# A 3 MB store that is issued from ScalarE's DMA queue instead of SyncE's, in the first stage of an attention and convolution kernel

## The chip, the cores and the metric

The kernel runs on one core of a Trainium2 chip. The core has TensorE (PE, matrix multiplies; PEld is its weight load), VectorE (DVE), ScalarE (ACT), GpSimd (POOL) and SyncE (SP), each with its own list of instructions, and 16 DMA engines that move data between the memory in the chip's package (HBM) and the on-core memory (SBUF). Engines wait for each other on semaphores; a DMA raises its semaphore by 16 when it has landed. DMAs are issued here from SyncE; ScalarE can issue them too. The metric is the device time of one execution in microseconds. Before the change it was 1502.47 us, the median of 3 runs (1499.99 to 1504.12).

## The reference

The input `x` is 8 images of 128 channels and 64 by 64 pixels, in float32. Two blocks are computed. The first is an attention within each image row (64 queries, 64 keys):

```
q, k, v = x·wq + bq, x·wk + bk, x·wv + bv          (per pixel, over channels)
attn = softmax(q·k / sqrt(128))                    (over the keys of the same row)
x1 = x + (attn·v) * Wp
```

The second is a linear attention over all pixels of an image, on the projection and on a convolved copy of it, followed by a projection and a batch normalisation with fixed statistics:

```
qkv = w_qkv · x1                                   (384 channels)
dw  = depthwise 5x5 convolution of qkv
agg = per group of 8 channels, w_pw · dw
ms  = [qkv, agg], in heads of 8: q = relu, k = relu, v with a column of ones
kv  = sum over pixels of k·v ;  out = q·kv ;  att = out / (its last column + 1e-15)
result = x1 + batchnorm(w_proj · att)
```

## The kernel before

The kernel has a short preparation and three stages. The first stage (`phase_a`) computes the row attention, `x1`, the projection `qkv` and the first sums of the linear attention. The second (`phase_b`) reads `qkv` back by channel and does the convolution. The third (`phase_c`) computes the output. `x1` and `qkv` go through HBM between the stages.

In the first stage the 32768 pixels are cut into 64 steps of 512 pixels, and four steps make a set, so there are 16 sets (0 to 15). The loop over sets has four steps written out (`slot(it, j)`, j from 0 to 3), and each engine runs its own copy of the loop, some steps out of phase with the work: in slot number a, attention scores are computed for step a, `x1` for step a - 1, and the projection for step a - 2. What one engine makes and another uses is guarded by a semaphore; there is no other order.

The parts that the change and the prediction touch are these.

- SyncE, per slot: waits until `x1` of an earlier step is ready, stores it (256 KB, L288), and loads `x` two steps ahead (256 KB, L106). In the third slot of a set (j = 2) it also stores the projection of the set before, 3 MB, in one DMA of 48 groups of 128 partitions of 128 numbers (L123). It waits first until both copying engines are done with that set (L294, L295) and until the store before has landed (L297).
- TensorE, per slot: three matmuls for the scores' left side `y` (L344), values (L352), two transposes of the probabilities (L360), half of the projection (`project`, L331), scores (L375), the attention's output (L383), sums for the linear attention (L395), the other half of the projection.
- ScalarE, per slot: `y` out of the accumulator (L443), the transposed probabilities out of it (L448), the upper half of `x` in the reduced format that the multiplies use (L433, which waits for the load of `x`), a tile of the projection out (L418, L426, L421), the exponential (L457), the upper half of `x1` (L463), another tile of the projection out.
- VectorE, per slot: values out (L518), a tile of the projection out, row maxima and shifts (L523, L527), `x1` (L535), row sums and probabilities (L540 to L546), another tile out.
- GpSimd, per slot: the lower halves of `x` (L484) and of `x1` (L493).

A tile of the projection is written to `raw_stage`, which has two halves for even and odd sets. Before the first tiles of a set, ScalarE and VectorE wait until the store of the set two before has landed (L415, `raw_stored`).

The store of the last set is cut up differently: three small pieces (one head of each of q, k and v) at the end of the stage, and the rest after the second stage's first load. That load (L637) waits for the fifteen large stores (L662).

Of the kernel before, what the change touches and what calls it, by code (L numbers as in the profile page):

```python
# [44 lines left out]
SET_TILES = 16  # L45
SETS = TILES // SET_TILES
UNROLL = SET_TILES // STEP_TILES
# [3 lines left out]
HEADS = C // D  # L51
KINDS = 3
GROUPS = KINDS * HEADS
# [29 lines left out]
def back(it, j, lag, unroll):  # L83

    return it - (lag - j + unroll - 1) // unroll, (j - lag) % unroll


def within(i, n):

    return not isinstance(i, int) or 0 <= i < n  # L90


def past(n, least):

    return not isinstance(n, int) or n >= least
# [8 lines left out]
def load_x(sp, args, keep, it, j):  # L104

    sp.dma_start(keep["x_in"][:, j, :], args["x"][bass.ds(it // 2, 1), :, bass.ds(it % 2 * UNROLL * STEP + j * STEP, STEP)]  # L106
                 .rearrange("a c t -> (a c) t")).then_inc(keep["x_loaded"][j], 16)


def load_taps(sp, args, keep, h, s):  # L110


    for first in range(0, P, QUADRANT):
        left, right = max(0, TAPS_FIRST - (first + QUADRANT - 1)), min(3 * P, TAPS_END - first)
        sp.dma_start(keep["hankel"][s][first:first + QUADRANT, :, left:right],
                     bass.AP(args["taps"].tensor, (s * HEADS + h) * D * TAPS_ROW + first + left,
                             [[1, QUADRANT], [TAPS_ROW, D], [1, right - left]])).then_inc(keep["taps_loaded"][s], 16)


def store_raw(sp, keep, raw_dram, it, first, end, stored):  # L120

    src = keep["stage"][:, bass.ds(it % 2 * STAGE, STAGE)].rearrange("p (g t) -> p g t", g=GROUPS)
    sp.dma_start(raw_dram[first:end, :, bass.ds(it * SET_TILES * D, SET_TILES * D)].rearrange("g p t -> p g t"),  # L123
                 src[:, first:end, :]).then_inc(stored, 16)
# [107 lines left out]
def phase_a(nc, args, keep, raw_dram, x1_dram):  # L232
    with ExitStack() as ctx:
# [6 lines left out]
        def sem(name):  # L240
            return ctx.enter_context(nc.semaphore(name))
# [24 lines left out]
        raw_stored = keep["raw_stored"]  # L266
# [9 lines left out]
        qkv_mm, even_out, odd_out = sem("qkv_mm"), sem("even_out"), sem("odd_out")  # L276
# [3 lines left out]
        @block.sync  # L280
        def _(sp):
            def slot(it, j):
                n = UNROLL * it + j
                ic, jc = back(it, j, 2, UNROLL)
                if within(ic, SETS):

                    sp.wait_ge(x1_done, n - 1)
                    sp.dma_start(x1_dram[bass.ds(n - 2, 1), :, :].rearrange("a c t -> (a c) t"), x1[:, jc, :]).then_inc(x1_stored[jc], 16)  # L288
                il, jl = back(it, j, -2, UNROLL)
                if within(il, SETS):  # L290
                    load_x(sp, args, keep, il, jl)
                if j == 2 and past(it, 1):

                    sp.wait_ge(even_out, SET_TILES // 2 * it)  # L294
                    sp.wait_ge(odd_out, SET_TILES // 2 * it)  # L295
                    if past(it, 2):
                        sp.wait_ge(raw_stored, 16 * (it - 1))  # L297
                    if within(it, SETS):
                        store_raw(sp, keep, raw_dram, it - 1, 0, GROUPS, raw_stored)
                    else:  # L300

                        for s in range(KINDS):
                            store_raw(sp, keep, raw_dram, SETS - 1, s * HEADS, s * HEADS + 1, keep["head_stored"][s])


            for s in range(2):
                load_taps(sp, args, keep, 0, s)
            for j in range(UNROLL):
                slot(0, j)
            with sp.Fori(1, SETS - 1) as it:  # L310
                for j in range(UNROLL):
                    slot(it, j)
            for j in range(UNROLL):
                slot(SETS - 1, j)
            for j in range(UNROLL):
                slot(SETS, j)
            for j in range(UNROLL):
                sp.wait_ge(x1_stored[j], 16 * SETS)
# [90 lines left out]
        def tile_out(eng, copy, relu, c, ic, jc, t, done):  # L409

            eng.wait_ge(qkv_mm, STEP_TILES * c + t + 1)
            if t < 2 and past(c, 2):
                eng.wait_ge(kv_mm, c - 1)
            if t < 2 and jc == 0 and past(ic, 2):
                eng.wait_ge(raw_stored, 16 * (ic - 1))  # L415
            src = ps_qkv[t % 2]
            at = ic % 2 * STAGE
            copy(stage[:, bass.ds(at, STAGE)].rearrange("p (g t d) -> p g t d", g=GROUPS, d=D)[:, :, STEP_TILES * jc + t, :],  # L418
                 src[:, 0:QKV].rearrange("p (g d) -> p g d", d=D))
            relu(k1[:, jc % 2, t, :], src[:, C:2 * C])  # L420
            copy(v1[:, jc % 2, t, :, 0:QUADRANT], src[:, 2 * C:3 * C].rearrange("p (g e) -> p g e", e=QUADRANT)).then_inc(done, 1)  # L421

        @block.scalar
        def _(act):
            def relu(out, src):
                return act.activation(out, src, ACT.Relu)  # L426

            def x_upper(it, j):
                a = UNROLL * it + j
                act.wait_ge(x_loaded[j], 16 * (it + 1))  # L430
                if past(a, 2):
                    act.wait_ge(y_mm, a - 1)
                act.copy(x_hi[:, j % 2, :], x_in[:, j, :]).then_inc(x_hi_done, 1)  # L433

            def slot(it, j):
                a = UNROLL * it + j
                (ia, ja), (ib, jb), (ic, jc) = (back(it, j, lag, UNROLL) for lag in (-1, 1, 2))
                b, c = a - 1, a - 2
                if within(it, SETS):
                    act.wait_ge(y_mm, a + 1)  # L440
                    if past(a, 2):
                        act.wait_ge(s_mm, a - 1)
                    act.activation(y[:, j % 2, :], ps_y[:], ACT.Identity, bias=keep["key_bias"][:, 0:1]).then_inc(y_out, 1)  # L443
                if within(ib, SETS):
                    act.wait_ge(pt_mm, b + 1)
                    if past(b, 1):
                        act.wait_ge(o_mm, b)
                    act.copy(probs_t[:], ps_pt[:]).then_inc(pt_out, 1)  # L448
                if within(ia, SETS):
                    x_upper(ia, ja)  # L450
                if within(ic, SETS):
                    tile_out(act, act.copy, relu, c, ic, jc, 0, even_out)
                if within(it, SETS):
                    act.wait_ge(shift_done, a + 1)
                    if past(a, 1):
                        act.wait_ge(probs_done, a)
                    act.activation(ps_s[:, :, W:2 * W], shifted[:], ACT.Exp, scale=SCALE).then_inc(exp_done, 1)  # L457
                if within(ib, SETS):
                    act.wait_ge(x1_done, b + 1)
                    if past(b, 2):  # L460

                        act.wait_ge(qkv_mm, STEP_TILES * (b - 1))
                    act.copy(x1_hi[:, jb % 2, :], x1[:, jb, :]).then_inc(x1_hi_done, 1)  # L463
                if within(ic, SETS):
                    tile_out(act, act.copy, relu, c, ic, jc, 2, even_out)

            x_upper(0, 0)
            for j in range(UNROLL):
                slot(0, j)
            with act.Fori(1, SETS - 1) as it:  # L470
                for j in range(UNROLL):
                    slot(it, j)
            for j in range(UNROLL):
                slot(SETS - 1, j)
            for j in range(2):
                slot(SETS, j)
# [854 lines left out]
```

## Time and profile before

| | |
|---|---|
| median of 3 runs | 1502.47 us |
| the profiled execution | 1500.59 us |
| its span in the trace | 1498.7 us |
| mean granted clock of TensorE | 0.983 |
| TensorE busy | 1386.4 us (93%) |
| VectorE busy | 1240.9 us (83%) |
| ScalarE busy | 953.0 us (64%) |
| GpSimd busy | 488.1 us (33%) |
| moved by DMA | 259.80 MB |

The first stage runs from about 10 to 446 us of the span, the second to about 1180 us, the third to the end. The times in the rows below are microseconds from the start of the span; "SPq" is SyncE's queue of instructions that issue DMAs, and a duration there is that of the issue, not of the transfer. In brackets stands how long an engine was idle before an instruction and what ended that.

### The profile page before, as it was taken

The page shows a single profiled execution, that of the slowest core. Times are in us where ns is not written, and L with a number is a line of the kernel's source. Part 1 is how long each engine was busy: PE and PEld are TensorE (multiplying, and loading weights), DVE is VectorE, ACT ScalarE, POOL GpSimd, SP SyncE. Part 2 cuts the span into 40 slices and gives each one's busy share as a digit, 9 for nine tenths or more (in the row PEclk, how much of TensorE's full clock was granted, in tenths as well). Part 3 has the DMA queues.
Part 4 walks back from the last instruction along what each step waited for, and adds up shares of the span by engine and source line. Part 5 has one row for each costly group of instructions (what it writes and reads, how often), then busy time and mean ns, then how long its engine had stood idle before and what let it go on. Part 6 is the DMA issues. An engine that isn't in the chain of part 4 may idle for free. (4 is left out here: it accounts for less than half of the span.)

```text
span 1498.7 us, 40713 instructions
## 1 busy us (share of the span) xinstructions
PE 1386.4 (93%) x14071; PEld 1276.6 (85%) x14071; DVE 1240.9 (83%) x2480; ACT 953.0 (64%) x1671; POOL 488.1 (33%) x375
## 2 busy tenths in 40 slices
PE   5999998999977999999999999999999899999998
PEld 4788887878767999888999988899998799999997
DVE  4777777877767999999999999999997666767665
ACT  3666665666655668666766866676684466666664
POOL 3343433443331111110011111011110477777775
PEclk8999999999988999999999999999999899999999
DMA  5557576676749866677866667776662454555552
GB/s 131 174 169 226 178 222 192 198 218 184 225 136 271 200 154 166 173 193 193 195 167 162 160 175 193 194 184 174 162 163 62 150 162 157 166 156 159 163 157 73
DMA packets 265759, 259.80 MB, mean 173 GB/s; under 512 B 13440, under 2 KB 226688, under 8 KB 259584
## 3 DMA queue, kind: packets, MB, share of 16 engines
q1 hardware_dynamic: 265728, 259.40, 63.3%
q8 instruction: 17, 0.28, 0.1%
q14 instruction: 14, 0.11, 0.0%
HBM read 158.69 MB, written 100.66 MB: 173 GB/s over the span
## 5 line engine op out<-in xcount | busy, mean ns | idle before, releaser
L725 PE MATMUL ps_dw<-raw_hi,hankel_hi 128*128 128x256 f32 x1152 | 348.1, 302 | 23.7 <-DVE raw_lo L890 9.9
L727 PE MATMUL ps_dw<-raw_hi,hankel_lo 128*128 128x256 f32 x1152 | 332.1, 288 | 0.0
L726 PE MATMUL ps_dw<-raw_lo,hankel_hi 128*128 128x256 f32 x1152 | 331.7, 288 | 0.0
L725 PEld LDWEIGHTS ps_dw<-raw_hi,hankel_hi 128*128 128x128 f32 x1152 | 220.9, 192 | 33.2 <-issue 33.2
L890 DVE TENSOR_TENSOR raw_lo<-raw_stage,raw_hi 128x256 fp32r<-128x256 f32 x384 | 233.1, 650 | 13.0 <-ACT raw_hi L828 8.2
L828 ACT CAST raw_hi<-raw_stage 128x512 fp32r<-128x512 f32 x192 | 228.5, 1190 | 10.3 <-DMA raw_stage<-raw_qkv 10.3
L726 PEld LDWEIGHTS ps_dw<-raw_lo,hankel_hi 128*128 128x128 f32 x1152 | 220.9, 192 | 0.0
L727 PEld LDWEIGHTS ps_dw<-raw_hi,hankel_lo 128*128 128x128 f32 x1152 | 220.4, 191 | 0.0
L886 DVE TENSOR_TENSOR hankel_lo<-hankel,hankel_hi 128x768 fp32r<-128x768 f32 x192 | 185.2, 965 | 8.1 <-ACT hankel_hi L823 8.0
L1172 POOL TENSOR_TENSOR att_t_lo<-att_t,att_t_hi 128x1024 fp32r<-128x1024 f32 x64 | 151.6, 2369 | 87.7 <-ACT att_t_hi L1145 87.7
L823 ACT CAST hankel_hi<-hankel 128x768 fp32r<-128x768 f32 x192 | 161.3, 841 | 4.8 <-DVE dw_v L960 3.8
L1140 ACT COPY att_t<-ps_t 128x512 f32<-128x512 f32 x128 | 68.9, 591 | 114.0 <-PE ps_t L1100 114.0
L687 POOL TENSOR_TENSOR hankel<-hankel,consts 128x192 f32<-128x192 f32 x48 | 40.4, 842 | 290.1 <-DMA hankel<-in_taps 283.4
L418 DVE COPY raw_stage<-ps_qkv 128x384 f32 (+1 forms) x128 | 70.9, 554 | 70.4 <-PE ps_qkv L333 69.3
L331 PE MATMUL ps_qkv<-wqkv_hi,x_hi 128*128 128x384 f32 x256 | 100.6, 393 | 30.6 <-ACT v L421 22.3
L484 POOL TENSOR_TENSOR x_lo<-x_in,x_hi 128x512 fp32r<-128x512 f32 x64 | 81.8, 1279 | 139.2 <-ACT x_hi L433 139.2
L493 POOL TENSOR_TENSOR x_lo<-x,x_hi 128x512 fp32r<-128x512 f32 x64 | 81.7, 1277 | 130.1 <-ACT x_hi L463 130.1
L1091 PE MATMUL ps_n<-kv_and_ksum,q 128*128 (+1 forms) x512 | 105.8, 288 | 2.1 <-DVE att L1215 1.2
L1091 PE MATMUL ps_n<-kv_and_ksum,raw_stage 128*128 (+1 forms) x512 | 105.6, 288 | 0.0
L836 ACT CAST dw_t_hi<-ps_tr 128x512 fp32r<-128x512 f32 x64 | 37.4, 584 | 106.2 <-PE ps_tr L744 106.2
L1215 DVE TENSOR_TENSOR att<-ps_n,den_inv 128x256 f32<-128x256 f32 x256 | 90.8, 417 | 2.9
L1091 PEld LDWEIGHTS ps_n<-kv_and_ksum,q 128*128 128x128 f32 x512 | 84.8, 192 | 9.2 <-ACT q L1132 2.9
(146 smaller groups left out, 3389.6 us busy)
## 6 DMA issues: line engine op xcount, KB each, us to landing
raw_stage<-raw_qkv SPq DMA_DIRECT2D x48, 1024.0 KB, 8.9
raw_qkv<-raw_stage SPq DMA_DIRECT2D x15, 3072.0 KB, 12.7
hankel<-in_taps SPq DMA_DIRECT2D x96, 292.0 KB, 5.9
hankel<-in_taps SPq DMA_DIRECT2D x96, 290.0 KB, 6.6
x_in<-in_x SPq DMA_DIRECT2D x64, 256.0 KB, 3.7
x_steps<-x SPq DMA_DIRECT2D x64, 256.0 KB, 2.2
q_aggregated<-raw_stage SPq DMA_DIRECT2D x256, 64.0 KB, 2.0
raw_stage<-q_aggregated SPq DMA_DIRECT2D x64, 256.0 KB, 3.4
```

The lines of the kernel that those rows point to most:

```text
L331: pe.matmul(ps_qkv[i][:, 0:QKV], x1_hi[:, jc % 2, at], keep["wqkv_hi"][:], start=True, stop=False)
L484: pool.tensor_tensor(x_lo[:, j % 2, :], x_in[:, j, :], x_hi[:, j % 2, :].bitcast(F32), ALU.subtract).then_inc(x_lo_done, 1)
L725: pe.matmul(out, hankel_hi[k][:, c, at], raw_hi[k][:, c, :, tiles], start=m == 0, stop=False)
L726: pe.matmul(out, hankel_hi[k][:, c, at], raw_lo[k][:, c, :, tiles], start=False, stop=False)
L727: mm = pe.matmul(out, hankel_lo[k][:, c, at], raw_hi[k][:, c, :, tiles], start=False, stop=m == 2)
L823: act.copy(hankel_hi[k][:], hankel[s][:, 2 * k:2 * k + 2, :]).then_inc(taps_hi_done, 1)
L828: act.copy(raw_hi[k][:, :, :, 1:1 + BATCH_TILES], raw[s][:, :, 2 * k:2 * k + 2].rearrange("p (b t) c -> p c b t", b=B)).then_inc(raw_hi_do ...
L886: dve.tensor_tensor(hankel_lo[k][:], hankel[s][:, 2 * k:2 * k + 2, :], hankel_hi[k][:].bitcast(F32), ALU.subtract).then_inc(taps_lo_done, 1)
L890: sub = dve.tensor_tensor(raw_lo[k][:, c, :, 1:1 + BATCH_TILES], raw[s][:, :, 2 * k + c].rearrange("p (b t) -> p b t", b=B), raw_hi[k][:, ...
L1091: mm = pe.matmul(ps_n[:, t, s * NUM:(s + 1) * NUM], q, nums[:, s, bass.ds(bn_ * NUM, NUM)], start=True, stop=True)
L1172: pool.tensor_tensor(att_lo[:, jt % 2], att_t[:, jt % 2], att_hi[:, jt % 2].bitcast(F32), ALU.subtract).then_inc(att_lo_done, 1)
L1215: dve.tensor_tensor(att[:, jn % 2, t].rearrange("p s (h e) -> p s h e", e=D), src[:, t, :, 0:C].rearrange("p s (h e) -> p s h e", e=D), sp ...
```

## The change

SyncE no longer issues the 3 MB stores of sets 0 to 14. ScalarE issues them, each at the end of the fourth slot (j = 3) of the following set, after its last copy there, with the same three waits. SyncE keeps the loads of `x`, the stores of `x1`, and the three small stores of the last set, ahead of which it no longer waits for the store before. On ScalarE the first two sets are written out instead of one, since the third wait begins with the second store, and its loop runs over sets 2 to 14.

```diff
@@ SyncE, slot(it, j)
-                if j == 2 and past(it, 1):
-
-                    sp.wait_ge(even_out, SET_TILES // 2 * it)
-                    sp.wait_ge(odd_out, SET_TILES // 2 * it)
-                    if past(it, 2):
-                        sp.wait_ge(raw_stored, 16 * (it - 1))
-                    if within(it, SETS):
-                        store_raw(sp, keep, raw_dram, it - 1, 0, GROUPS, raw_stored)
-                    else:
-
-                        for s in range(KINDS):
-                            store_raw(sp, keep, raw_dram, SETS - 1, s * HEADS, s * HEADS + 1, keep["head_stored"][s])
+                if j == 2 and not within(it, SETS):
+
+                    sp.wait_ge(even_out, SET_TILES // 2 * SETS)
+                    sp.wait_ge(odd_out, SET_TILES // 2 * SETS)
+                    for s in range(KINDS):
+                        store_raw(sp, keep, raw_dram, SETS - 1, s * HEADS, s * HEADS + 1, keep["head_stored"][s])
@@ ScalarE, end of slot(it, j), after the tile of line 465
+                if j == 3 and past(it, 1) and within(it, SETS):
+
+                    act.wait_ge(even_out, SET_TILES // 2 * it)
+                    act.wait_ge(odd_out, SET_TILES // 2 * it)
+                    if past(it, 2):
+                        act.wait_ge(raw_stored, 16 * (it - 1))
+                    store_raw(act, keep, raw_dram, it - 1, 0, GROUPS, raw_stored)
@@ ScalarE, the loop over sets
-            for j in range(UNROLL):
-                slot(0, j)
-            with act.Fori(1, SETS - 1) as it:
+            for it in range(2):
+                for j in range(UNROLL):
+                    slot(it, j)
+            with act.Fori(2, SETS - 1) as it:
```

The new lines are six fewer on SyncE, so L418 of the kernel before is L412 after, and so on down to ScalarE's part. In SyncE's loop, the third slot, with the instructions that go marked by a minus (ISA and REGISTER_ALU rows are waits and address arithmetic):

```order
 L106 ISA x2
 L106 DMA x_in<-in_x 128x512
-L294 REGISTER_ALU
-L297 ISA
-L123 ISA
-L123 DMA raw_qkv<-raw_stage 128x48x128
 L287 REGISTER_ALU
 L288 ISA
```

The store and its waits stood between a load of `x` and the next slot's store of `x1`; nothing stands there now. On ScalarE the end of the loop's fourth slot and what follows it, before:

```order
L418 COPY raw_stage<-ps_qkv 128x48x8
L426 ACTIVATE k<-ps_qkv 128x128
L421 COPY v<-ps_qkv 128x4x32
L470 REGISTER_ALU
L470 COMPARE_AND_BRANCH
L443 ACTIVATE y<-ps_y,key_bias 128x512
L448 COPY probs_t<-ps_po 128x256
```

And the same place now:

```order
L412 COPY raw_stage<-ps_qkv 128x48x8
L420 ACTIVATE k<-ps_qkv 128x128
L415 COPY v<-ps_qkv 128x4x32
L462 REGISTER_ALU
L123 ISA
L123 DMA raw_qkv<-raw_stage 128x48x128
L472 REGISTER_ALU
L472 COMPARE_AND_BRANCH
L437 ACTIVATE y<-ps_y,key_bias 128x512
L442 COPY probs_t<-ps_po 128x256
```

The store stands between the slot's last copy and the next slot's `y`. In program order it has moved from the middle of a set's third slot to the end of its fourth.

## Rows read from the trace of the kernel before

**Rows 1.** A stretch: PE, PEld, DVE, ACT, POOL busy us, clock, DMA share, GB/s.

```profile
60.00:420.00 360.00, 331.30 (x5776) 289.64 (x5774) 276.68 (x799) 220.04 (x605) 140.62 (x110) 0.99 0.66 201
```

**Rows 2.** Waits in 0 to 480 us: who waited for whom, us, times, longest.

```profile
ACT x_hi L433 <- DMA x_in<-in_x: 45.3, 15, 5.2
...
PE ps_qkv L331 <- ACT v L421: 22.3, 14, 2.1
```

**Rows 3.** SyncE's queue in the first stage: start us, us, line, DMA issued.

```profile
56.95 0.41 SPq L123 DMA_DIRECT2D raw_qkv<-raw_stage  x1
...
187.94 0.39 SPq L123 DMA_DIRECT2D raw_qkv<-raw_stage  x1
192.05 5.46 SPq L288 DMA_DIRECT2D x_steps<-x  x1
197.75 1.04 SPq L106 DMA_DIRECT2D x_in<-in_x  x1
...
422.98 0.39 SPq L123 DMA_DIRECT2D raw_qkv<-raw_stage  x1
```

**Rows 4.** Timeline, steps around 200 us: start, us, engine, line, [idle before <-releaser].

```profile
187.27 0.28 DVE L421 COPY v<-ps_qkv 128x128 f32<-128x128 f32 x1
...
193.13 0.71 ACT L443 ACTIVATE y<-ps_y,key_bias 128x512 f32<-128x512 f32 x1
...
194.03 0.44 PE L331 MATMUL ps_qkv<-wqkv_hi,x_hi 128*128 128x384 f32 x1 [0.20 <-POOL x_lo L493]
...
194.13 0.62 ACT L433 CAST x_hi<-x_in 128x512 fp32r<-128x512 f32 x1
...
195.49 0.56 DVE L418 COPY raw_stage<-ps_qkv 128x384 f32 x1 [0.98 <-PE ps_qkv L333]
...
199.12 0.27 ACT L421 COPY v<-ps_qkv 128x128 f32<-128x128 f32 x1
199.26 0.71 ACT L443 ACTIVATE y<-ps_y,key_bias 128x512 f32<-128x512 f32 x1
...
200.06 0.37 ACT L448 COPY probs_t<-ps_po 128x256 f32<-128x256 f32 x1
...
201.38 0.69 PE L375 MATMUL ps_s<-x_in,y 128*64 128x64 f32 x16
...
203.69 0.62 ACT L433 CAST x_hi<-x_in 128x512 fp32r<-128x512 f32 x1 [3.26 <-DMA x_in<-in_x]
...
205.08 0.44 PE L331 MATMUL ps_qkv<-wqkv_hi,x_hi 128*128 128x384 f32 x1 [2.00 <-ACT v L421]
...
207.15 0.69 ACT L443 ACTIVATE y<-ps_y,key_bias 128x512 f32<-128x512 f32 x1 [0.32 <-PE ps_y L346]
```

**Rows 5.** Stretches of 1 us around 200 us, columns as in rows 1.

```profile
192.00:193.00 1.00, 1.00 (x9) 0.86 (x8) 0.93 (x6) 1.00 (x4) 0.38 (x1) 1.00 0.97 290
...
205.00:206.00 1.00, 0.92 (x5) 0.92 (x6) 0.60 (x2) 0.85 (x3) 0.74 (x2) 1.00 0.67 254
206.00:207.00 1.00, 1.00 (x7) 0.86 (x6) 0.88 (x2) 0.82 (x3) 1.00 (x1) 1.00 0.91 209
207.00:208.00 1.00, 1.00 (x12) 1.00 (x10) 0.50 (x3) 0.69 (x1) 0.21 (x1) 1.00 0.20 61
```

**Rows 6.** DMA issues of the page: count, KB each, median us to landing.

```profile
raw_qkv<-raw_stage SPq DMA_DIRECT2D x15, 3072.0 KB, 12.7
...
x_in<-in_x SPq DMA_DIRECT2D x64, 256.0 KB, 3.7
```

**Rows 7.** End of the first stage: timeline, SyncE's queue, and one wait.

```profile
434.49 0.27 ACT L421 COPY v<-ps_qkv 128x128 f32<-128x128 f32 x1
...
445.24 1.60 SPq L123 DMA_DIRECT2D raw_qkv<-raw_stage  x3
447.49 0.34 SPq L637 DMA_DIRECT2D raw_stage<-raw_qkv  x1
...
PE ps_dw L725 <- DVE raw_lo L890: 9.9, 1, 9.9
```

## The prediction

> **What bounds the kernel now.** I read the stretch table first. Over the regular part of the first stage (60 to 420 us) TensorE is busy 331.3 of 360 us at a granted clock of 0.99 of 2.4 GHz, ScalarE only 220.0 [rows 1]. So TensorE sets the pace, and what can be won there is its idle time. The waits come next: ScalarE waited 15 times, 45.3 us in all, at the cast of x (L433) for the load of x to land, and TensorE waited 14 times, 22.3 us in all, at the projection (L331) for ScalarE's copy of v (L421) [rows 2]. There are fifteen large stores in this stage, one per set from set 0 to set 14, so the two counts point at the store.
>
> The queue of SyncE shows how. The 3 MB store is issued at 187.94 in 0.39 us. The next transfer, a store of x1, is tried at 192.05 and its issue is held for 5.46 us. The load of x behind it is issued at 197.75 and takes 1.04 us more [rows 3]. In the timeline the cast that needs this load starts at 203.69, after 3.26 us of idle ScalarE; the copies behind it are late, and TensorE stands 2.00 us before its projection at 205.08 [rows 4]. The y activations (L443), one per step, mark the pace: 193.13, 199.26, 207.15. A clean step is 6.13 us, the one with the late load 7.89 [rows 4]. Over the stage, the first store at 56.95 and the fifteenth at 422.98 are 14 sets apart, 26.15 us a set [rows 3]; four clean steps are 24.5. That is 1.6 us lost per set.
>
> **What is removed.** SyncE no longer issues the store, so the load of x is no longer queued behind it. If the load then comes as it does in the other steps (3.7 us to landing [rows 6]), every one of the 15 stalls goes. Its price is TensorE's own row: 22.3 us [rows 2]. The other way to count, 15 sets of 1.63 us, gives 24.4; I take 22.3 and keep 24.4 as the far end. SyncE's two waits in the loop on the projection's copies go too, and cost nothing either way: the queue waited there for copies already due.
>
> **What is added on ScalarE.** The store now stands behind the last copy of the set's fourth step (L421, 199.12 to 199.39 in the set shown [rows 4]), where SyncE issued it after the second step. Both engines' copies that it waits for were made in the second step, so its three waits are met. The price is the issue itself. On SyncE 0.39 us passed between the end of VectorE's copy that released it (187.27 plus 0.28) and the issue, and the issue took 0.39 [rows 3, 4]. So ScalarE's next instruction, y at 199.26, comes up to 0.8 us late, and so does its copy of the transposed probabilities (L448), from 200.06 to 200.86, done 0.37 later at 201.23. TensorE needs that at 201.38 [rows 4]. The issue just fits under TensorE's projection matmuls: zero. Were it as long as the held issues on SyncE (1.04 us, nearest row above), the copy would be 0.5 us too late, 7 us in 15 sets. No row shows a DMA issued from ScalarE; nearest is the 0.39 us of the same store into an empty queue, and ScalarE's queue is empty each time. I take zero, with 0 to +7 kept.
>
> **What becomes late next.** The stage buffer has two halves. Set k+2 writes the half that the store of set k reads, and both copying engines wait for that store at the set's first step (L415). Before, the store was issued nearly two steps earlier and landed after 12.7 us [rows 6] with 13 us to spare. Now it does not. With the set shown: the issue comes between 199.39 and 199.78; I take 199.6. VectorE's first copy into the half stands at 195.49 in the step that begins with y at 193.13; the one that needs the store is three steps later, so 195.49 + 3 x 6.13 = 213.9 [rows 4]. That leaves 14.3 us for a transfer that took 12.7 alone. But in its flight SyncE now issues x transfers, which before queued up behind it. One pair (a store of x1 and a load of x, 256 KB each) is issued near 204.4, in the middle; a second near 210.5, near the end. During the store the DMA engines are 0.97 busy, at 290 GB/s; a pair by itself used 0.67 + 0.91 + 0.20 = 1.8 us of them [rows 5]. So the first pair delays the store by 1.8 us, and the second, which meets only its last two microseconds, by something between nothing and 1.8. With 0.7 the landing is 199.6 + 12.7 + 1.8 + 0.7 = 214.8, 0.9 us after VectorE wants it. If the pairs hid wholly in the store's gaps the lateness would be zero (the store would be 1.6 us early); with both pairs counted in full it is 2.0.
>
> VectorE passes such a delay on. It is busy from that copy to the end of its step, and its x1 leads over ScalarE's cast and GpSimd's subtraction to TensorE's first projection, which already waits 0.20 us for GpSimd at 194.03 [rows 4]. So 0.9 us late is 0.9 us of the step. Fourteen sets (2 to 15) make this wait: 14 x 0.9 = 12.6 us, with 0 to 28 as bounds.
>
> One rule of the Trainium skill speaks against hoping for more: the page "DMA: Bandwidth & Descriptors", section "Issuing engines are not separate DMA queues", says that transfers from different issuing engines share the same 16 DMA engines and interleave, and that a second issuer saves only issue time. The 0.97 agrees with it: a second queue adds no room. By that rule the pairs' 3.6 us would all be paid, the 2.0 us end.
>
> **The end of the stage.** The second stage's first load waits for all fifteen stores (L662). Before, that load went out at 447.49, with the last big store long landed [rows 7]. Now that store leaves after ScalarE's copy at 434.49 (plus 0.27, plus 0.2), at 434.96, and alone lands at 447.7; one 256 KB store of x1 and the three small stores issued at 445.24 [rows 7] add about 1 us. That makes 448.7, so the load is 1.2 us late, and TensorE's start hangs on it: it waited 9.9 us for what is made from that load [rows 7]. Plus 1.2, between 0 and 3.
>
> **The sum.** -22.3 + 0 + 12.6 + 1.2 = -8.5 us against the profiled execution, 1500.59 us (span 1498.7, the rest outside it): 1492.1. The median of the runs, 1502.47, is 1.9 above it, so 1494. The lateness at which nothing is won is (22.3 - 1.2) / 14 = 1.5 us a set.
>
> **Rivals.** (a) The store arrives in time. For it: 14.3 us against 12.7, and loads may fill gaps. Then -22.3 + 1.2 = -21.1: 1481.
>
> (b) SyncE stays held: its transfers wait for the big store although that is in another queue, so the change does not do what it says. For it: the hold of 5.46 us came at the next issue, not at the store's own, so something beyond SyncE's instruction was full [rows 3]; nothing shows whether another queue shares it. Then the load comes as late after the store as before: the cast started 203.69 - 187.94 = 15.75 us after the issue. From 199.6 that is 215.35, where the cast of that step is due at 194.13 + 18.4 = 212.5 [rows 4]: 2.8 us late instead of 3.26. A lateness of 3.26 cost 1.76, so 1.5 is absorbed and 1.3 paid; the pairs follow the store, which lands in time. 15 x 1.3 = 19.5, so -22.3 + 19.5 + 1.2 = -1.6: 1501. The same page, "Queues, rings and completion order", says that SyncE and ScalarE have separate rings but no descriptor generator of their own, which would be this mechanism, and that an engine alternates between rings packet by packet, which would be the forecast.
>
> (c) Slower: the store overruns by both pairs. The wait at L415 is 2.0 us or more per set, decided from the 1.5 us above: 28 + 1.2 - 22.3 = +6.9, so 1509. For it: the 1.8 us of a pair twice, and a busy share that leaves no gap. Against: the second pair comes when little of the store is left.
>
> **How the numbers follow.** Forecast 0.42, (a) 0.18, (b) 0.18, (c) 0.22. The range reaches from (a) to just beyond (c), 1480 to 1511; the forecast's own is 1488 to 1500. A measurement of this kernel tells about 0.3% (4.5 us) from no change. Faster by more: all of (a), 0.32 of the forecast, 0.03 of (b): 0.53. Same: 0.09 of the forecast, 0.13 of (b), 0.03 of (c): 0.25. Slower: the rest, 0.22.
>
> **What would show it.** ScalarE's wait for the load of x at L433 gone from the waits; in its place waits of ScalarE and VectorE at L418 for the store to land, about 14 of them, near 1 us; the store's landing near 15 us instead of 12.7; SyncE's issues of x1 and x all at 0.35 us, none at 5. Fifteen issues of the store from ScalarE at 0.39 us, with no idle behind them. Wrong would be: long issues on SyncE still (then b), no wait at L418 (then a), waits there of 2 us (then c), or ScalarE standing still while the store is being issued.

## The result, and the profile after

The changed kernel takes 1484.28 us, median of 4 runs (1483.25 to 1485.62), where the kernel before takes 1501.23, median of 4 runs (1499.36 to 1504.12). The ratio is 0.9886 [0.9866, 0.9905], 17 us less. The profiled execution of after took 1483.25 us (span 1480.9), 17.3 less than that of before. The forecast was 8.5 less; the time lies in its range, 3 us above rival (a).

ScalarE's part stands six lines higher in the new kernel (L443 is L437, L418 is L412, L421 is L415, L433 is L427), and the second stage two lower (L637 is L639). The stretch of [rows 1] after the change:

```profile
60.00:420.00 360.00, 345.73 (x6063) 299.40 (x6062) 286.32 (x839) 229.76 (x634) 145.63 (x114) 1.00 0.69 207
```

TensorE is busy 345.7 us where it was 331.3, and the clock, which averaged 0.99, is now 1.00. The waits that answer to [rows 2], again in 0 to 480 us:

```profile
DVE raw_stage L412 <- DMA raw_qkv<-raw_stage: 8.3, 5, 2.0
...
ACT raw_stage L412 <- DMA raw_qkv<-raw_stage: 6.4, 7, 1.5
...
ACT x_hi L427 <- DMA x_in<-in_x: 4.7, 1, 4.7
...
PEld ps_qkv L325 <- ACT v L415: 3.8, 5, 0.9
```

The wait of the cast for `x`, 45.3 us in 15 times, is down to one at the start of the kernel. That one was there before too (5.23 us at the third cast, at 26.04, ahead of the first large store), so fourteen of the fifteen waits belonged to the store. At the projection TensorE's matmuls no longer wait for ScalarE's copy of v; only its weight loads still do, 5 times. In their place VectorE waited 5 times and ScalarE 7 times for the store to land, where the prediction looked for about 14 times near 1 us. ScalarE's timeline over the place where the store is issued (start, duration, idle before):

```profile
186.21 0.71 ACT L437 ACTIVATE y<-ps_y,key_bias 128x512 f32<-128x512 f32 x1
...
191.65 0.47 ACT L412 COPY raw_stage<-ps_qkv 128x384 f32 x1
191.67 0.39 ACTq L123 DMA_DIRECT2D raw_qkv<-raw_stage  x1
192.01 0.28 ACT L420 ACTIVATE k<-ps_qkv 128x128 f32<-128x128 f32 x1
192.19 0.27 ACT L415 COPY v<-ps_qkv 128x128 f32<-128x128 f32 x1
192.58 0.69 ACT L437 ACTIVATE y<-ps_y,key_bias 128x512 f32<-128x512 f32 x1
...
198.63 0.71 ACT L437 ACTIVATE y<-ps_y,key_bias 128x512 f32<-128x512 f32 x1
...
207.29 0.48 ACT L412 COPY raw_stage<-ps_qkv 128x384 f32 x1 [0.86 <-DMA raw_qkv<-raw_stage]
```

The row to look at is the second one of the middle group. In the program the issue stands behind the copies of L412, L420 and L415. In the trace it starts at 191.67, 0.02 us after the first of them began and 0.8 before the last ended (192.19 plus 0.27). The queue that issues DMAs runs ahead of the engine's arithmetic, as far as its waits are met. The next `y` comes 6.37 us after the one before, and the one behind that 6.05 later: the 0.2 us that the issue costs are made up in one step. The last row shows the new wait, three steps later.

SyncE's queue in the same stretch, and at the end of the stage (answering to [rows 3] and [rows 7]):

```profile
191.27 0.35 SPq L288 DMA_DIRECT2D x_steps<-x  x1
192.01 0.34 SPq L106 DMA_DIRECT2D x_in<-in_x  x1
197.56 0.35 SPq L288 DMA_DIRECT2D x_steps<-x  x1
198.15 0.94 SPq L106 DMA_DIRECT2D x_in<-in_x  x1
203.67 0.35 SPq L288 DMA_DIRECT2D x_steps<-x  x1
...
426.25 1.99 SPq L123 DMA_DIRECT2D raw_qkv<-raw_stage  x3
429.75 0.34 SPq L639 DMA_DIRECT2D raw_stage<-raw_qkv  x1
```

No issue is held. The store is in flight from 191.67 to about 207, and the stores of `x1` go out in 0.35 us all the while; the one held issue of before was 5.46. The load that goes out beside the store, at 198.15, takes 0.94 to issue and 7.2 us to land. The page's rows that answer to [rows 6] have the large store at 14.7 us instead of 12.7 and the median load of `x` at 4.4 instead of 3.7:

```profile
raw_qkv<-raw_stage ACTq DMA_DIRECT2D x15, 3072.0 KB, 14.7
...
x_in<-in_x SPq DMA_DIRECT2D x64, 256.0 KB, 4.4
```

**Where the 17.3 us are.** The fifteen issues of the store, of which the first and the last are 14 sets apart, mark the pace again:

```profile
66.17 0.47 ACTq L123 DMA_DIRECT2D raw_qkv<-raw_stage  x1
...
241.37 0.39 ACTq L123 DMA_DIRECT2D raw_qkv<-raw_stage  x1
266.12 0.39 ACTq L123 DMA_DIRECT2D raw_qkv<-raw_stage  x1
290.85 0.39 ACTq L123 DMA_DIRECT2D raw_qkv<-raw_stage  x1
...
414.97 0.41 ACTq L123 DMA_DIRECT2D raw_qkv<-raw_stage  x1
```

A set took 26.15 us before [rows 3]. After, the mean is (414.97 - 66.17) / 14 = 24.91, and a set with no wait in it, like the two in the middle, 24.74. What was removed in the 14 sets is therefore 14 x (26.15 - 24.74) = 19.7 us. What came back there is 14 x (24.91 - 24.74) = 2.4 us, in the sets whose store lands late. (VectorE's five waits say nearly the same: 8.3 us, less the 0.98 us that it stands there anyway [rows 4], make 3.4.) The end of the stage, from the small stores to the second stage's first load, was 2.25 us [rows 7] and is 3.50 (426.25 to 429.75): 1.25 more. The start is 1.0 us shorter (the second store of `x1` at 35.37 instead of 36.34). That is not shown to come from the change: in the runs below this point lies anywhere between 34.7 and 36.3 us, on either queue. The sum, -19.7 + 2.4 + 1.25 - 1.0 = -17.05, is close to the measured 17.3.

The time of the kernel before differs more from one group of runs on a chip to the next than that of after: its medians were 1501.2, 1500.4, 1493.3 and 1496.5 us, those of after 1484.3 and 1482.5. So a ratio below is always to the kernel before as run beside it, and a difference to the changed kernel across groups is good to about 2 us.

### The profile page after: what moved, and what is told of

The parts are those of the page before. It is cut to its first block and busy times, and to the rows that moved or that the text cites. A ratio compares the mean times of both kernels' runs of the same rounds, so it can differ in the third digit from the quotient of the medians.

```text
span 1480.9 us, 40673 instructions
## 1 busy us (share of the span) xinstructions
PE 1383.3 (93%) x14071; PEld 1272.3 (86%) x14071; DVE 1236.8 (84%) x2480; ACT 952.2 (64%) x1671; POOL 488.2 (33%) x375
## 5 line engine op out<-in xcount | busy, mean ns | idle before, releaser
L727 PE MATMUL ps_dw<-raw_hi,hankel_hi 128*128 128x256 f32 x1152 | 348.2, 302 | 25.2 <-DVE raw_lo L892 11.4
L892 DVE TENSOR_TENSOR raw_lo<-raw_stage,raw_hi 128x256 fp32r<-128x256 f32 x384 | 233.2, 650 | 14.3 <-ACT raw_hi L830 8.7
L412 DVE COPY raw_stage<-ps_qkv 128x384 f32 (+1 forms) x128 | 70.7, 552 | 75.6 <-PE ps_qkv L327 67.2
L325 PE MATMUL ps_qkv<-wqkv_hi,x_hi 128*128 128x384 f32 x256 | 99.8, 390 | 15.8 <-POOL x_lo L495 11.8
## 6 DMA issues: line engine op xcount, KB each, us to landing
raw_qkv<-raw_stage ACTq DMA_DIRECT2D x15, 3072.0 KB, 14.7
```

Of the source, the lines that this page charges most:

```text
L325: pe.matmul(ps_qkv[i][:, 0:QKV], x1_hi[:, jc % 2, at], keep["wqkv_hi"][:], start=True, stop=False)
L727: pe.matmul(out, hankel_hi[k][:, c, at], raw_hi[k][:, c, :, tiles], start=m == 0, stop=False)
L892: sub = dve.tensor_tensor(raw_lo[k][:, c, :, 1:1 + BATCH_TILES], raw[s][:, :, 2 * k + c].rearrange("p (b t) -> p b t", b=B), raw_hi[k][:, ...
```

## The experiments

Two theories of the gain were tried against each other first. By Q it is the queue: the load of `x` no longer stands behind the store in SyncE's queue, whenever the store is issued. By T it is the time: the store leaves a slot and a half later, and any queue would do. The other runs split the losses.

**The store back on SyncE's queue, at the new time.** ScalarE's issue is taken out, SyncE's first three sets are written out instead of one, and this is added in SyncE's slot j = 0, behind its `x` pair (the rest of the edit is left out):

```diff
...
+                if j == 0 and past(it, 2):
+                    sp.wait_ge(even_out, SET_TILES // 2 * (it - 1))
+                    sp.wait_ge(odd_out, SET_TILES // 2 * (it - 1))
+                    if past(it, 3):
+                        sp.wait_ge(raw_stored, 16 * (it - 2))
+                    store_raw(sp, keep, raw_dram, it - 2, 0, GROUPS, raw_stored)
...
```

> The 3 MB store goes back to SyncE's queue, but at the time at which ScalarE issues it in the changed kernel: behind the x pair of the next set's first slot, about 1 us after ScalarE's issue. Theory Q (what counts is that the load of x is in another queue than the store): the load behind the store is held again, ScalarE waits about 45 us in 15 sets at the cast of x, and the time is that of before, 1498 to 1503 us. Rival T (what counts is the time in the set at which the store goes out, the queue does nothing): no such wait, 1483 to 1487 us as the changed kernel.

1486.66 us, 0.991 [0.9883, 0.9937]. The time is near T's, the waits are those of Q. In 60 to 440 us:

```profile
ACT x_hi L435 <- DMA x_in<-in_x: 30.0, 14, 2.6
...
PE ps_qkv L333 <- ACT v L423: 12.4, 13, 1.4
```

And in SyncE's queue:

```profile
194.06 0.39 SPq L123 DMA_DIRECT2D raw_qkv<-raw_stage  x1
198.73 4.93 SPq L288 DMA_DIRECT2D x_steps<-x  x1
203.90 1.05 SPq L106 DMA_DIRECT2D x_in<-in_x  x1
```

The next issue is held for 4.93 us and the cast waits for the load in each set, 2.1 us on average (30.0 / 14) where it was 2.9 ((45.3 - 5.2) / 14). Neither theory is enough: the hold is a matter of the queue, but how late it makes the load is a matter of the time. Here the store goes out about 0.5 us earlier within its slot than before (measured from the `y` of that slot), which leaves the held load more room.

**The half microsecond undone.** The run above, with its wait for VectorE's copies raised, so that a copy of VectorE within the slot releases the store, as it did before (shown against the run above):

```diff
...
-                    sp.wait_ge(odd_out, SET_TILES // 2 * (it - 1))
+                    sp.wait_ge(odd_out, SET_TILES // 2 * it - UNROLL)
...
```

> Run e1 (the store on SyncE's queue, behind the x pair of the next set's first slot), but the store waits in that slot for VectorE's last copy, as it in effect did in the kernel before, so that it goes out about 0.5 us later in the slot. Theory L: the cast's wait goes from 2.2 back to about 3.2 us per set and TensorE's idle from 12 to 20 us or more: 1496 to 1503 us. Rival T (which slot of the set it is decides): as e1, 1484 to 1489 us.

1491.98 us, 0.9989 [0.9977, 1.0002]: no clear gain over the kernel before. The absolute time missed what was expected, since the kernel before, run beside it, was at 1493.34, and the wait grew less than expected (33.2 us in 14, 2.4 each). In 60 to 440 us:

```profile
ACT x_hi L435 <- DMA x_in<-in_x: 33.2, 14, 3.1
...
PE ps_qkv L333 <- ACT v L423: 15.3, 14, 1.8
```

So by the times the later set and slot gain little by themselves, 1.4 us between the medians; most of what the first run gained came from its place within the slot. TensorE's wait, 15.3 us where the trace of the kernel before has 22.3, leaves room for a small gain of the slot.

**Queue and time apart, in one group of runs.** The store on ScalarE's queue, but issued when SyncE issued it before: in slot j = 2, behind `y`, with the same three waits. Beside it the changed kernel and the first experiment once more.

```diff
                     act.activation(y[:, j % 2, :], ps_y[:], ACT.Identity, bias=keep["key_bias"][:, 0:1]).then_inc(y_out, 1)
+                if j == 2 and past(it, 1) and within(it, SETS):
+                    act.wait_ge(even_out, SET_TILES // 2 * it)
+                    act.wait_ge(odd_out, SET_TILES // 2 * it)
+                    if past(it, 2):
+                        act.wait_ge(raw_stored, 16 * (it - 1))
+                    store_raw(act, keep, raw_dram, it - 1, 0, GROUPS, raw_stored)
...
-                if j == 3 and past(it, 1) and within(it, SETS):
...
```

> ScalarE's queue at the time of the kernel before: the store is issued in the set's third slot behind the activation for y, when VectorE's last copy of the second slot is done. This fills the fourth corner beside before (SyncE, old time), e1 (SyncE, new time) and the changed kernel (ScalarE, new time). Theory Q+P (the queue brings the load of x behind the store to land 13 us after the store's issue instead of 15.5, the new time adds 0.5 to 1.6 us of room; either alone is nearly enough, since ScalarE may be 1.5 us late for nothing): the load is due 12.5 us after the issue, so ScalarE waits about 0.5 us per set and TensorE hardly at all, and the early store means no wait at line 412: 1478 to 1484 us. Rival T (only the time matters): as the kernel before, 1490 to 1502 us.

> The changed kernel once more, so that it stands in one sitting with the next two and with the kernel before, whose time has differed between sittings (1500 and 1493 us): 1482 to 1487 us by every theory. If the kernel before is again near 1493, the ratio is 0.993 to 0.995 instead of 0.989.

> Run e1 again (SyncE's queue, new time), to stand in one sitting with the other two. Theory Q+P: 1484 to 1489 us, 2 to 4 us above the changed kernel, whatever the kernel before has in this sitting, since TensorE's stalls of 0.9 us do not let its clock fall. If e1's gain was an accident of the first sitting: as the kernel before.

| store of the set | at its old time | at its new time |
|---|---|---|
| on SyncE's queue | 1496.49 (before) | 1486.81, 0.9938 [0.9915, 0.9961] |
| on ScalarE's queue | 1480.69, 0.9894 [0.9872, 0.9916] | 1482.50, 0.9901 [0.9879, 0.9923] (after) |

The queue alone is worth 15.8 us, more than the whole change. The new time is worth 9.7 us on SyncE's queue, where it is the later slot and the half microsecond together, and costs about 2 on ScalarE's, where the intervals overlap (in this run of after VectorE waited 4 times for the store, 5.6 us). The stretch and ScalarE's issue at the old time:

```profile
60.00:420.00 360.00, 346.23 (x6067) 299.81 (x6066) 287.15 (x841) 229.95 (x638) 146.92 (x115) 1.00 0.70 211
```

```profile
203.10 0.71 ACT L437 ACTIVATE y<-ps_y,key_bias 128x512 f32<-128x512 f32 x1
...
204.03 0.39 ACTq L123 DMA_DIRECT2D raw_qkv<-raw_stage  x1
```

```profile
208.23 0.35 SPq L288 DMA_DIRECT2D x_steps<-x  x1
208.82 0.93 SPq L106 DMA_DIRECT2D x_in<-in_x  x1
...
423.46 1.30 SPq L123 DMA_DIRECT2D raw_qkv<-raw_stage  x3
425.79 0.34 SPq L639 DMA_DIRECT2D raw_stage<-raw_qkv  x1
```

Here the cast waits for no load after 60 us, where the expectation had half a microsecond a set, and nothing waits at L412 for the store. The load that goes out beside the store lands 7.0 us after its issue, 208.82 + 7.0 - 204.03 = 11.8 after the store's; before it was 197.75 + 5.9 - 187.94 = 15.7. The end of the stage takes 2.33 us (423.46 to 425.79), as before.

The page "DMA: Bandwidth & Descriptors" of the Trainium skill says, in the section "Issuing engines are not separate DMA queues", that issuing from several engines saves only the issuing time, which is usually small. The left column of the table differs: 15.8 us for the same store at the same time, because a small load with a deadline no longer stands behind it. The measurement decides. The section "Queues, rings and completion order" of the same page of the Trainium skill says that SyncE and ScalarE each have a ring of their own on every DMA engine and that the engine alternates between rings. The trace agrees: the load issued beside the store lands 11.8 us after the store's issue, and the store itself takes 14.2 in the median.

**The store one slot earlier on ScalarE's queue.**

```diff
-                if j == 3 and past(it, 1) and within(it, SETS):
+                if j == 2 and past(it, 1) and within(it, SETS):
```

> The changed kernel, but ScalarE issues the store at the end of the set's third slot instead of the fourth, 6.1 us earlier. Theory Q: the store still keeps the load of x free, and now lands some 6 us before the stage buffer is needed, so the waits of VectorE and ScalarE for the store at line 412 (3.4 us beyond VectorE's usual idle in 5 sets) go, and the second stage's first load no longer waits 1.2 us for the last store: 1484 - 3.4 - 1.2, so 1478 to 1482 us. Rival T: the fourth slot is the good place, the third slot (where SyncE issued it) the bad one: 1490 to 1502 us.

1480.39 us, 0.9867 [0.9824, 0.991]. No wait for the store at L412, none for the load at the cast after 60 us. That is 3.9 us under the changed kernel, which answers to the two losses counted there (2.4 and 1.25).

**The issue put where the prediction had it.** The store waits for ScalarE's copies of the slot as well, so that it cannot run ahead of them:

```diff
-                    act.wait_ge(even_out, SET_TILES // 2 * it)
+                    act.wait_ge(even_out, SET_TILES // 2 * it + UNROLL)
```

> The changed kernel, but the issue waits until ScalarE's last copy of that slot has ended (in the changed kernel it went out 0.8 us before that end, while the first of the three copies had just begun). This is where the prediction had put it. Theory A (the prediction failed because ScalarE's queue issues the DMA ahead of the copies still in its pipeline): the store goes out about 1 us later and lands 0.5 to 1 us after VectorE wants the half in nearly all 14 sets, 7 to 14 us in all instead of 3.4: 1488 to 1496 us. Rival B (the x pairs in the store's flight cost less than was reckoned, the place of the issue does not matter): waits at line 412 in as few sets as now, 1483 to 1487 us.

1487.82 us, 0.9923 [0.9902, 0.9944], 3.5 us above the changed kernel, just under the range of theory A. The timeline and the waits (60 to 440 us):

```profile
195.03 0.39 ACTq L123 DMA_DIRECT2D raw_qkv<-raw_stage  x1
195.94 0.69 ACT L437 ACTIVATE y<-ps_y,key_bias 128x512 f32<-128x512 f32 x1 [1.09 <-issue]
```

```profile
DVE raw_stage L412 <- DMA raw_qkv<-raw_stage: 16.2, 9, 2.6
```

VectorE waits 9 times, 16.2 us, which is 16.2 - 9 x 0.98 = 7.4 beyond its usual idle; ScalarE stands 1.09 us before `y`. That idle time is not what costs: the distances between stores in which none was late are 24.72 to 24.77 us (170.26 from 145.51, for one), the undisturbed pace, with the idle in them too. The store itself took 14.5 us in the median, and VectorE's copy comes about 14.5 us after its issue where it does not wait.

**The other way round: the loads on ScalarE's queue.** The kernel before, with the loads of `x` issued by ScalarE at the start of its slot, and the store left with SyncE where it was:

```diff
@@ SyncE, slot
-                il, jl = back(it, j, -2, UNROLL)
-                if within(il, SETS):
-                    load_x(sp, args, keep, il, jl)
@@ ScalarE, slot
+                il, jl = back(it, j, -2, UNROLL)
+                if within(il, SETS):
+                    load_x(act, args, keep, il, jl)
```

> The kernel before with its store where it was (SyncE, third slot), and instead the 62 loads of x that the first stage issues moved to ScalarE's queue, at the start of each slot. Theory Q: the loads are again in another queue than the store, so the wait at the cast of x goes as in the changed kernel; the store is early, so no wait for it at the stage buffer and none at the second stage's start: 1479 to 1484 us if ScalarE's 62 issues of 0.4 us hide as the fifteen did, up to 1490 if a part of them shows. Rival T: the store's place is unchanged, so the time is that of before, 1498 to 1503 us.

1475.28 us, 0.9831 [0.9786, 0.9875], the fastest of all. The pace is the undisturbed one, 24.7 us a set, and the first stage starts earlier: its first large store is issued at 50.17, where before it was 56.95 [rows 3].

**The five microseconds at the start.** The run with the loads on ScalarE's queue lies 5.1 us under the one with the store in slot j = 2. To see whether these come from the queue of loads at the start, the latter was run with the loads of the second stage's taps moved behind SyncE's first four slots:

```diff
-            for s in range(2):
-                load_taps(sp, args, keep, 0, s)
             for j in range(UNROLL):
                 slot(0, j)
+            for s in range(2):
+                load_taps(sp, args, keep, 0, s)
```

> Run e2 (ScalarE's queue, third slot), with the eight loads of the taps, which SyncE issues at the first stage's start ahead of the loads of x, moved behind the first set's x transfers. This is to test where run e4 (loads of x on ScalarE's queue) won 5 us more than e2: its first stage started 6 us earlier. If the x loads there queued behind the taps' loads: 1472 to 1477 us. If e4 won them elsewhere: 1479 to 1482 us as e2.

1475.93 us, 0.9881 [0.9856, 0.9905], 4.5 us under the same kernel with the taps first (1480.39, in another group of runs). The third cast of `x`, in this run and then in the changed kernel:

```profile
20.62 0.62 ACT L427 CAST x_hi<-x_in 128x512 fp32r<-128x512 f32 x1
```

```profile
25.78 0.62 ACT L427 CAST x_hi<-x_in 128x512 fp32r<-128x512 f32 x1 [4.67 <-DMA x_in<-in_x]
```

The one wait left at the cast was the load of `x` behind eight loads of taps in one queue; a shorter one, 1.97 us at 47.05, comes once in its place. This gain has nothing to do with the large store. It answers to the 5.1 us.

**The load ahead of the store of `x1`.** If the hold only strikes whatever is issued next, it should be enough in the kernel before to issue the load first and the store of `x1` behind it:

```diff
                     sp.wait_ge(x1_done, n - 1)
-                    sp.dma_start(x1_dram[...], x1[:, jc, :]).then_inc(x1_stored[jc], 16)
                 il, jl = back(it, j, -2, UNROLL)
                 if within(il, SETS):
                     load_x(sp, args, keep, il, jl)
+                if within(ic, SETS):
+                    sp.dma_start(x1_dram[...], x1[:, jc, :]).then_inc(x1_stored[jc], 16)
```

> The kernel before, all DMAs on SyncE and the store where it was; in each slot the load of x is issued ahead of the store of x1 instead of behind it. Theory L (TensorE pays for the lateness of the load of x beyond about 1.5 us, however the lateness is got rid of): the load comes at the head of what is held behind the store, about 1.3 us earlier, so ScalarE's wait at the cast falls from 3.2 to about 2 us per set and TensorE's idle at the projection from 22 us to 5 to 9 us in all: 1483 to 1490 us. Rival Q (only another queue frees the load): no change beyond 3 us, 1497 to 1503 us.

1498.09 us, 1.0036 [1.0015, 1.0056]: no gain. What was expected of it missed.

```profile
185.97 0.39 SPq L123 DMA_DIRECT2D raw_qkv<-raw_stage  x1
190.15 5.70 SPq L106 DMA_DIRECT2D x_in<-in_x  x1
196.03 1.03 SPq L292 DMA_DIRECT2D x_steps<-x  x1
```

```profile
201.62 0.62 ACT L434 CAST x_hi<-x_in 128x512 fp32r<-128x512 f32 x1 [3.17 <-DMA x_in<-in_x]
```

Now the load is the one that is held, for 5.70 us, and it lands 11.4 us after its issue began, 190.15 + 11.4 - 185.97 = 15.6 after the store's, as before (15.7). In both orders the load lands 2 to 3 us after the large store in its queue is done (13.4 us after its issue here, 12.7 in the kernel before).

**The store in two halves.** 24 of the 48 groups each, both issued by ScalarE, one right behind the other (the waits for the second semaphore are left out):

```diff
...
-                    store_raw(act, keep, raw_dram, it - 1, 0, GROUPS, raw_stored)
+                    store_raw(act, keep, raw_dram, it - 1, 0, GROUPS // 2, keep["first_stored"])
+                    store_raw(act, keep, raw_dram, it - 1, GROUPS // 2, GROUPS, raw_stored)
...
```

> The changed kernel, with ScalarE issuing each 3 MB store as two of 1.5 MB, one right behind the other. Theory H (an issue into a queue that still takes up a store holds its engine, on ScalarE as on SyncE): the second issue takes about 4 us (the issue behind the 3 MB store was held until 9.6 us after it, here half that), ScalarE stands meanwhile, and beyond 1 us of slack the step pays: 3 us x 15 = 45, so 1520 to 1540 us. Rival (ScalarE's queue takes both at once): second issue 0.4 us, 1483 to 1488 us.

1560.76 us (2 runs), 1.0451 [1.0413, 1.0489], more than was expected.

```profile
185.15 0.39 ACTq L123 DMA_DIRECT2D raw_qkv<-raw_stage  x1
185.74 4.80 ACTq L123 DMA_DIRECT2D raw_qkv<-raw_stage  x1
191.06 0.69 ACT L438 ACTIVATE y<-ps_y,key_bias 128x512 f32<-128x512 f32 x1 [5.18 <-issue]
```

```profile
60.00:420.00 360.00, 310.80 (x5035) 272.49 (x5034) 241.47 (x693) 191.75 (x528) 122.54 (x96) 0.90 0.57 175
```

The second half finds the queue occupied by the first, its issue is held for 4.80 us (4.1 to 4.8 over the stage), and ScalarE stands. This happened 13 times, 61.7 us in all. The clock of TensorE, 1.00 in the changed kernel's stretch, fell to 0.90 here, which the expectation did not have; how much of the excess it makes was not separated.

## Why the prediction was right or wrong

The direction and the place of the gain were right, the size was not: 17 us instead of 8.5, and 1484.28 lies below the forecast's own 1488 to 1500.

- **What bounds the kernel, and what is removed.** The stalls behind the store went, 14 of them: the fifteenth wait that the prediction counted is the one at the start, which has nothing to do with the store. The term of 22.3 us came out at 19.7. But two things that differ made up this number. In the kernel before, the 14 distances between stores are 27.94, 27.66 and 27.12 us for three sets and 25.76 on average for the other eleven. Against 24.74 the stall itself costs 1.0 us a set, less than the 1.6 that TensorE stood; the three long sets hold a stretch at the lower clock (last section) and are 1.4 to 2.2 us longer. The prediction read the 1.6 us a set as the late load alone.
- **ScalarE's issue, taken at zero.** Right in its amount: 0.39 us, no idle behind it, made up in one step. The reason given, that the issue behind the copies just fits, was not put to use, as the issue ran beside the copies. The run with the issue behind them bears it out with more to spare: `y` came 1.2 us later than usual there (steps of 7.33 and 5.06 us instead of 6.13 and 6.28) and the pace held. The run in halves shows that the zero hung on an empty queue.
- **What becomes late next, +12.6 us.** This is the step that failed; it measured 3.4 by VectorE's waits and 2.4 by the pace. It was one sum, 199.6 + 12.7 + 1.8 + 0.7 = 214.8 against a need at 213.9, and two of its terms were off. The issue was set behind ScalarE's last copy of the slot. It starts 0.8 us before that copy ends, which leaves the store 15.5 us instead of 14.3: in a set without a wait for the store it is issued at 241.37 and needed at 256.88.

```profile
256.88 0.56 DVE L412 COPY raw_stage<-ps_qkv 128x384 f32 x1 [1.17 <-PE ps_qkv L327]
```

And the two `x` pairs behind the issue, reckoned at 2.5 us on top of 12.7, cost 2.0 in the changed kernel (14.7; 14.1 to 16.1 over the stage) and 1.8 with the later issue (14.5). With 15.5 us for a store of 14.7, a set is late only when the store happens to be slow, 5 times in 14. The run with the issue behind the copies separates the two: with the place as predicted the lateness is 7.4, so 12.6 to 7.4 is about the price of the pairs and 7.4 to 3.4 the place of the issue.

The 1.8 us for a pair was too much. It took the store's busy share of 0.97 to mean that no room is left on the DMA engines, and so that whatever is added delays the store in full. The trace says otherwise. Before, with little beside the store, and after, with the pairs in its flight (DMA share and GB/s are the last two columns):

```profile
190.00:197.00 7.00, 6.80 (x166) 5.88 (x155) 5.88 (x20) 4.02 (x11) 2.56 (x2) 1.00 0.97 290
```

```profile
192.00:207.00 15.00, 14.45 (x228) 12.36 (x229) 11.45 (x33) 9.91 (x28) 6.69 (x6) 1.00 1.04 309
```

More was moved in each microsecond, 309 GB/s instead of 290, at a share that goes above 1. What raises the rate is not shown.
- **The end of the stage, +1.2 us.** Right: 1.25 from the small stores to the load.
- **Rival (a), the store in time, 1481.** What happened lies nearer to it than to the forecast, and the two runs that do bring the store in time on ScalarE's queue (1480.4 and 1480.7) have its number, in part by luck: its sum keeps 1.2 us for the end of the stage, which these two do not pay, and takes 22.3 us for stalls that measured 19.7. Its argument, that loads fill gaps in the store, is borne out only in part, as the store did grow by 2 us.
- **Rival (b), SyncE held by a store in another queue, 1501.** Refuted: its issues beside the store take 0.34 to 0.94 us. A weaker form holds: a load beside the store takes 7.0 to 7.2 us to land instead of 3.7, and it can afford that.
- **Rival (c), overrun by both pairs, 1509.** Refuted: the pairs cost 2.0 us and not their 3.6 us of DMA time, so the 2.0 us of lateness on which it rests did not come.

The reason that the prediction gave for the gain, that the load is no longer queued behind the store, is shown by the table of queue and time, and not by the change alone, which moved both. The new time, by which the gain was partly lost in the prediction's sum, does lose some: 1.8 us between the medians of that group, where the intervals overlap, and 3.9 in the comparison with the store one slot earlier.

## What to carry to other kernels

A large store does not belong in the queue that carries small loads with deadlines: putting a load ahead of the small store in that queue did not help here, moving either of the two to another queue did, and which one is moved is then a matter of where its issue and its landing have room. Count the time that a DMA has from when its issuing queue has its waits met, not from when the engine's arithmetic reaches that line. Do not give a compute engine two large issues in a row: here the second one stopped it.

## What the runs showed of the hardware

- An issue on ScalarE's queue runs ahead of ScalarE's copies: it began 0.8 us before the copy that stands ahead of it in the program had ended. If it is to come behind them, it needs a wait for them (1.09 us of idle, which cost nothing by itself).
- An issue into a queue that is still taken up by a large store holds its engine: 5.46 us on SyncE for a store of 3 MB, 4.1 to 4.8 on ScalarE for one of 1.5 MB. The other queue is not held at the same time (0.34 to 0.95 us). What is full during the hold is not shown.
- A pause of TensorE of about two microseconds (2.14, 1.86 and 1.61 us in the three cases) can be followed by a spell at the lower level of its clock (1.2 GHz). Stretches of 1 us of the kernel before, in the columns of [rows 1], the clock third from the end:

```profile
72.00:73.00 1.00, 0.07 (x10) 0.00 (x0) 0.97 (x4) 0.18 (x1) 0.00 (x0) 1.00 0.84 322
73.00:74.00 1.00, 0.00 (x0) 0.00 (x0) 0.28 (x1) 1.00 (x4) 0.48 (x1) 1.00 0.16 59
...
75.00:76.00 1.00, 1.00 (x5) 1.00 (x4) 0.54 (x2) 0.82 (x3) 0.94 (x1) 0.50 0.80 232
```

It happened in 3 of the 14 sets measured, near 75, 232 and 413 us, and in none of the sets after the change. This goes with the spread of the kernel before: its runs lie between 1489 and 1505 us, with a mean granted clock of 0.989 at the one end and 0.982 at the other, where the changed kernel's ten lie between 1480.8 and 1485.6. Why one stall brings the clock down and another, as long (2.04 us at 127.53, 2.00 at 205.08), does not, is open.
